# Decoder layer on one core: self-attention values at full width through DRAM, another head order, parts written out, zero-padded maxima rows

## The chip, the cores and the metric

The kernel runs on one core of a Trainium2 chip. The metric is the device time of one execution in microseconds (us). TensorE is PE in the profile (PEld its weight loads), VectorE is DVE, ScalarE is ACT, GpSimd is POOL, SyncE is SP. SP issues every DMA.

## The reference, cut to what matters

Input x has 4 batches of 512 tokens of 128 features. Three layers follow one another, each on a layer norm and each added to x:

```
xq, xk, xv = (x @ w.T for w in (wq, wk, wv))            # 1024 features each
xq, xk, xv = (a.reshape(bsz, 16, seqlen, 64) for ...)   # a plain reshape, no transpose
out = softmax(xq @ xk.T / 8) @ xv ;  x += out.reshape(bsz, seqlen, 1024) @ wo.T
```

Because of the plain reshape a "head" is a block of 32 tokens, and each token gives 16 of its 512 positions of 64 features. So self-attention is 64 independent groups of 32 tokens, each an attention over 512 positions. The second layer is a cross-attention to 77 context tokens with 16 heads of 8 features and a threshold below which scores are masked. The third is a mixture of 8 experts (top 2) and a shared one.

## The kernel before, in words

**Self-attention** (`self_attention`, L159) handles 2048 tokens in 8 parts of 256 tokens (8 groups each). A part is 32 steps k, four for each group (four blocks of 128 positions). Every engine runs the same hand-written step order.

In step k, TensorE (L611) makes the transposed scores of block k+3 (`scores_t_of`, L595: L604 with the keys as weights, L608 adds the key remainders and the row maxima), then the scores of block k+9 (`scores`, L560), used only for the maxima. After each fourth step it multiplies the four probability blocks with the values (`weighted`, L584), sums the totals (L591), and turns the maxima of the group two ahead (`turn_maxima`, L573). VectorE takes the maxima (L426) and divides; ScalarE copies the turned maxima into a row of `q_lo` (`max_row`, L384, four copies, at the start of steps 0, 4, 8 ...), takes the exponentials (L365) and evacuates projections; GpSimd adds up probabilities (L320, L323). L608 of the first block of a group waits for that group's `max_row`.

Between steps stand jobs that project the next part (`JOBS`, L126): the token transposes `xt` after step 1, the output projection `wo` of the part before after step 2 (L554), eight query/key jobs after steps 4 to 18, and the value jobs after steps 20, 24, 28 and 31. Numbers are split in a high and a low part of type fp32r, and a product is three matmuls (high x high, high x low, low x high: L538 to L540). The value job instead uses whole f32 numbers: eight matmuls onto 32 columns each (L548), because the result must lie with position t*16+c in row j*32+t. Its tokens `x_part` are added up by GpSimd (L309), its result goes straight to `vals` (L358).

`for_parts` (L242) writes out part 0 and part 7, and runs parts 1 to 6 as a register loop of three rounds with two parts each.

SP (L251) copies the high queries to the other half of the partitions (`double_queries`, L275) and the high keys to `keys_ones` (`keys_down`, L264), each two DMAs of 64 KB. Both wait for VectorE's remainders (`qk_ready`), and each doubling waits until the one before has landed.

**The head** of self-attention: statistics, transposes, eight query/key jobs in four PSUM banks (`bank_of`, L227, the first three free, then each waits until VectorE has read the job three back), then `START` (L137), an order of scores `s`, value jobs `v`, turned maxima `turn` and transposed scores `st` ahead of step 0.

**Cross-attention** (`cross_attention`, L732) handles 4 batches of 10 chunks. For a chunk, TensorE makes raw scores (L1145 to L1147), VectorE a mask (L1059), TensorE adds the negative maxima as a product over 16 rows (`shift`, L1149: L1153, then L1155 adds the mask), ScalarE takes the exponentials twice, GpSimd the remainder (L874), and TensorE weighs the values (L1168 to L1171). Small preparations of the next batch stand between (L1114 values, L1106 queries, L1122 scores for the maxima, whose reductions are VectorE's L1017).

## Time and profile before

| | us |
|---|---|
| median of 3 runs | 867.07 (866.58 to 869.3) |
| the profiled execution | 867.85 |
| its span, first to last instruction | 866.1 |
| outside the span | 1.75 |
| PE busy | 793.9 (92%) |
| head, up to the first `weighted` | 52.17 |
| mean granted TensorE clock, 1 is 2.4 GHz | 0.956 |

The profile is of one execution. A row of a timeline reads: start in us, duration in us, engine, line, operation, output<-input, shapes, count, and in brackets how long the engine was idle before it and who released it. Matmuls are pipelined: their durations overlap, so what one costs is the distance from its start to the next one's start.

### The profile page before, as it was taken

What the parts mean: (1) busy time and instruction counts of PE and PEld (TensorE: products, weight loads), DVE (VectorE), ACT (ScalarE), POOL (GpSimd) and SP (SyncE); (2) the same over time, 40 slices, a digit from 0 to 9 for tenths busy, and PEclk for the clock granted to TensorE, in tenths of its full rate; (3) what the DMA queues carried; (4) which work ended last, traced back from release to release, by engine and by line L of the source; (5) the groups of instructions that cost most, each with busy time, mean ns of one, the idle gap of its engine ahead of it and who ended that gap; (6) DMA issues with size and microseconds to landing.
All of it is one profiled execution on the core that took longest, in us unless ns stands there. A gap on an engine that the chain in (4) does not pass through costs nothing. (4 is left out here: it accounts for less than half of the span.)

```text
span 866.1 us, 15227 instructions
## 1 busy us (share of the span) xinstructions
PE 793.9 (92%) x4884; PEld 571.9 (66%) x4884; DVE 595.2 (69%) x1388; ACT 446.7 (52%) x925; POOL 362.1 (42%) x300
## 2 busy tenths in 40 slices
PE   2599999999899999899999996799999689999998
PEld 2266576676676675675766556566655578888887
DVE  4679678697497696597795757567686665554544
ACT  3377557476376575475665554255546442222221
POOL 5055545555355455355554555167765121000000
PEclk9699999999999999999999996699999589999999
DMA  4110201202102102002012027300000000000000
GB/s 149 30 46 24 66 16 33 54 19 51 35 19 51 37 20 62 22 19 65 23 28 59 19 56 167 115 0 1 1 1 0 1 0 2 13 1 13 1 13 13
DMA packets 38216, 29.12 MB, mean 34 GB/s; under 512 B 13536, under 2 KB 37344, under 8 KB 38000
## 3 DMA queue, kind: packets, MB, share of 16 engines
q1 hardware_dynamic: 38128, 28.03, 12.8%
q8 instruction: 45, 0.74, 0.4%
q14 instruction: 43, 0.35, 0.1%
HBM read 10.19 MB, written 1.05 MB: 13 GB/s over the span
## 5 line engine op out<-in xcount | busy, mean ns | idle before, releaser
L323 POOL TENSOR_TENSOR p_sum<-p_sum,probs 128x512 f32<-128x512 f32 x128 | 164.3, 1283 | 182.3 <-ACT probs L365 179.1
L426 DVE TENSOR_REDUCE neg_max<-scores 128x1 fp32r<-128x512 f32 x256 | 172.0, 685 | 39.0 <-PE scores L566 36.1
L365 ACT ACTIVATE probs<-scoresT 128x512 f32<-128x512 f32 x256 | 149.7, 598 | 41.3 <-PE scoresT L608 32.0
L584 PE MATMUL out_and_sum<-probs,vals_self 128*64 128x256 f32 x1024 | 124.6, 385 | 0.0
L384 ACT ACTIVATE q_lo<-out_and_sum 1x128 fp32r<-1x128 f32 x256 | 68.6, 268 | 108.4 <-PE out_and_sum L573 101.6
L604 PE MATMUL scoresT<-qk 128*128 128x512 f32 x256 | 114.0, 445 | 6.0 <-issue 5.8
L566 PE MATMUL scores<-qk 128*128 128x512 f32 x256 | 104.4, 410 | 8.8 <-DMA qk<-qk 8.4
L320 POOL TENSOR_TENSOR p_sum<-probs 128x512 f32<-128x512 f32 x64 | 81.7, 1277 | 67.6 <-ACT probs L365 66.7
L608 PE MATMUL scoresT<-q_lo,keys_ones 128*128 128x512 f32 x256 | 103.3, 404 | 6.7 <-ACT q_lo L384 6.1
L1255 ACT ACTIVATE gate<-g 128x512 f32<-128x512 f32 x72 | 43.0, 597 | 118.1 <-PE u L1371 118.1
L1280 DVE TENSOR_TENSOR hidden<-gate,u 128x512 f32<-128x512 f32 x72 | 49.5, 688 | 78.9 <-ACT gate L1255 78.9
L584 PEld LDWEIGHTS out_and_sum<-probs,vals_self 128*64 128x64 f32 x1024 | 67.8, 136 | 49.2 <-issue 16.4
L1384 PEld LDWEIGHTS y<-down,hidden 128*128 128x128 f32 x576 | 74.8, 193 | 9.3 <-issue 4.2
L1384 PE MATMUL y<-down,hidden 128*128 128x128 f32 x576 | 75.5, 277 | 3.8 <-DVE cw L1321 3.8
L874 POOL TENSOR_TENSOR e_lo<-e,e_hi 128x512 fp32r<-128x512 f32 (+1 forms) x40 | 52.1, 1303 | 52.0 <-ACT e_hi L948 52.0
L354 ACT ACTIVATE qk<-projected 64x512 fp32r<-64x512 f32 x120 | 70.6, 588 | 3.1 <-PE projected L540 2.3
L604 PEld LDWEIGHTS scoresT<-qk 128*128 128x128 f32 x256 | 48.7, 190 | 35.0 <-issue 18.3
L566 PEld LDWEIGHTS scores<-qk 128*128 128x128 f32 x256 | 49.3, 193 | 25.8 <-issue 10.0
L454 DVE STREAM_TRANSPOSE turned<-out_and_sum 128x256 f32<-128x256 f32 x64 | 28.8, 450 | 51.1 <-PE out_and_sum L591 50.3
L608 PEld LDWEIGHTS scoresT<-q_lo,keys_ones 128*128 128x128 f32 x256 | 49.2, 192 | 13.9 <-issue 6.3
L441 DVE TENSOR_TENSOR q_lo<-projected,qk 64x256 fp32r<-64x256 f32 x120 | 50.4, 420 | 4.7 <-ACT qk L354 3.0
L947 ACT ACTIVATE e<-scores 128x512 f32<-128x512 f32 (+1 forms) x40 | 23.9, 598 | 52.7 <-PE scores L1155 52.6
(204 smaller groups left out, 1456.2 us busy)
## 6 DMA issues: line engine op xcount, KB each, us to landing
qk<-qk SPq DMA_DIRECT2D x128, 64.0 KB, 2.0
keys_ones<-qk SPq DMA_DIRECT2D x128, 64.0 KB, 2.0
ctx_rep<-in_ctxT SPq DMA_DIRECT2D x4, 616.0 KB, 7.6
up<-in_up SPq DMA_DIRECT2D x2, 1024.0 KB, 6.8
x_res<-in_x SPq DMA_DIRECT2D x4, 256.0 KB, 3.7
down<-in_down SPq DMA_DIRECT2D x1, 1024.0 KB, 9.0
out<-x_res SPq DMA_DIRECT2D x4, 256.0 KB, 2.3
attn<-in_wqT SPq DMA_DIRECT2D x1, 512.0 KB, 5.5
```

The source lines that it names most:

```text
L320: pool.tensor_tensor(total, probs[:, (ml - 1) % PB, :], probs[:, ml % PB, :], ALU.add).then_inc(sum_step, 1)
L323: pool.tensor_tensor(total, total, probs[:, ml % PB, :], ALU.add)\
L354: last = act.activation(qk[slot][own, :, :, h * PAIRS + i, :], made[own], ACT.Copy)
L365: act.activation(probs[:, ml % PB, :], st[:, ml % 2, :], ACT.Exp, scale=DH ** -0.5).then_inc(p_ready, 1)
L384: last = act.activation(row[:, b * P:(b + 1) * P], ov[GT * b:GT * b + 1, (gl + 1) % 2, 0:P], ACT.Copy)
L426: dve.tensor_reduce(neg_max[:, ml // KB % 4, ml % KB * GT:ml % KB * GT + 1], sc[:, ml % 2, :], AX.X, ALU.max, negate=True).then_inc(max_re ...
L566: pe.matmul(sc[:, ml % 2, :], flat(0)[:, b * P:(b + 1) * P], flat(1), start=True, stop=True)\
L584: pe.matmul(ov[DH * odd:DH * odd + DH, gl % 2, 0:HALF], vals[:, gl, b, :], probs[:, (gl * KB + b) % PB, HALF * odd:HALF * odd + HALF], sta ...
L604: pe.matmul(out, keys, flat(0), start=True, stop=False)
L608: pe.matmul(out, keys_ones[:, k // KB % 2, b * P:(b + 1) * P], q_lo[s][:, g_of].rearrange("p c t -> p (c t)"), start=False, stop=True).the ...
L874: pool.tensor_tensor(p_lo[0:r, n % 4], e[0:r, n % 2], p_hi[0:r, n % 4].bitcast(F32), ALU.subtract)\
L1384: last = pe.matmul(down_bank(i)[:, m * D:(m + 1) * D], hidden[:, n % 3, m * P:(m + 1) * P], down[:, chunk, :], start=(c % 2 == 0 and m == ...
```

## The change

1. Values. The value job becomes three fp32r matmuls of 512 columns, 128 tokens by 512 features (`wv_hi`, `wv_lo` are made in the head by ScalarE and GpSimd). ScalarE puts the result in `staged`; SP writes half a part (512 KB) to DRAM (`values_out`) and reads it back in four DMAs of 128 KB into the position layout (`values_in`). `vals` has two slots. TensorE waits for the landed values at steps 3 and 19. The jobs stand after steps 20, 22, 26 and 28.
2. Head. Eight PSUM banks for the eight query/key jobs; key remainders first and half of the query remainders among them, the other four between the first maxima; queries are doubled and keys copied as soon as ScalarE has made the high parts (`hi_ready`, in the steps too), with a semaphore for even and one for odd groups; the first two value jobs ahead of the scores.
3. The parts are written out, with no register loop.
4. Cross-attention. `head_row_r` and `neg_maxT` get 128 rows, of which 112 are zero, so L1153 is a product over 128 rows; GpSimd clears both once.

Removed as well: `x_part`, its semaphore and `whole_tokens`. Moved alone, and not shown below: the two remainders of `rest` now stand in `q_low` and `k_low`.

```diff
-        20: ("v", 0), 24: ("v", 1), 28: ("v", 2), 31: ("v", 3)}
+        20: ("v", 0), 22: ("v", 1), 26: ("v", 2), 28: ("v", 3)}
...
-START = [("s", 0), ("s", 1), ("s", 2), ("s", 3), ("v", 0), ("turn", 0), ("s", 4), ("v", 1), ("s", 5), ("st", 0),
-         ("s", 6), ("st", 1), ("v", 2), ("s", 7), ("s", 8), ("v", 3), ("st", 2), ("turn", 1)]
+EAGER = (0, 1, 4, 5)
+LOW_QUERIES = [0, 1, 4, 5, 6, 7, 2, 3]
+START = [("v", 0), ("v", 1), ("s", 0), ("q", 6), ("s", 1), ("q", 7), ("s", 2), ("q", 2), ("s", 3), ("q", 3), ("turn", 0),
+         ("s", 4), ("v", 2), ("s", 5), ("st", 0), ("v", 3), ("s", 6), ("st", 1), ("s", 7), ("s", 8), ("st", 2), ("turn", 1)]
...
+    wv_hi, wv_lo = sb("wv_hi", [P, C * DH], F32R), sb("wv_lo", [P, C * DH], F32R)
+    staged = sb("staged_vals", [P, 2, KB * 4 * DH], F32)
+    across = t["vals_across"]
-    vals = sb("vals_self", [P, HG, KB, DH], F32)
+    vals = [sb(f"vals_self{s}", [P, HG, KB, DH], F32) for s in range(2)]
...
-            return (pj, ov)[i // 2 % 2][:, i % 2, :]
+            return (sc, st, pj, ov)[i // 2][:, i % 2, :]
...
-        steps(0, 0, False, True)
-        with eng.Fori(0, (PARTS - 2) // 2) as r:
-            steps(r * 2 + 1, 1, True, True)
-            steps(r * 2 + 2, 0, True, True)
-        steps(PARTS - 1, (PARTS - 1) % 2, True, False)
+        for part in range(PARTS):
+            steps(part, part % 2, part > 0, part < PARTS - 1)
...
-                sp.wait_ge(qk_ready, (g // HG + 1) * PAIRS)
+                sp.wait_ge(hi_ready, (g // HG + 1) * PAIRS)
...
             def double_queries(g):
 
-                sp.wait_ge(qk_ready, (g // HG + 1) * PAIRS)
-                if g >= 1:
-                    sp.wait_ge(q_doubled, g * 32)
+                sp.wait_ge(hi_ready, (g // HG + 1) * PAIRS)
+                if g >= 2:
+                    sp.wait_ge(q_doubled[g % 2], g // 2 * 32)
                 for h, own in enumerate(halves):
-                    sp.dma_start(flat_half(g, 0, h, halves[1 - h]), flat_half(g, 0, h, own)).then_inc(q_doubled, 16)
+                    sp.dma_start(flat_half(g, 0, h, halves[1 - h]), flat_half(g, 0, h, own)).then_inc(q_doubled[g % 2], 16)
+
+            def values_out(part, n):
+
+                sp.wait_ge(v_ready, part * 4 + 2 * n + 2)
+                sp.dma_start(across[part, n], staged[:, n, :]).then_inc(vals_written[n], 16)
+
+            def values_in(part, n):
+
+                sp.wait_ge(vals_written[n], (part + 1) * 16)
+                for j in range(4):
+                    source = across[part, n].rearrange("(g t) (j r) -> t g j r", t=GT, j=4)[:, :, j, :]
+                    target = vals[part % 2][j * GT:j * GT + GT, 4 * n:4 * n + 4].rearrange("p g b d -> p g (b d)")
+                    sp.dma_start(target, source).then_inc(vals_landed[n], 16)
 
             sp.wait_ge(ones_ready, 5)
-            for g in range(4):
-                double_queries(g)
+            double_queries(0)
+            double_queries(1)
+            values_out(0, 0)
+            double_queries(2)
+            double_queries(3)
             for g in range(PARTS * HG):
                 keys_down(g)
-                ahead = g - g % HG + 2 * ((g + 2) % HG) + (HG if g % HG >= HG - 2 else 0)
-                if (g + 2) % HG < HG // 2:
-                    for q in (ahead, ahead + 1):
-                        if 4 <= q < PARTS * HG:
-                            double_queries(q)
+                part, gl = g // HG, g % HG
+                if gl >= HG - 2 and part + 1 < PARTS:
+                    double_queries((part + 1) * HG + 2 * (gl - HG + 2))
+                    double_queries((part + 1) * HG + 2 * (gl - HG + 2) + 1)
+                if gl == HG - 1 and part + 1 < PARTS:
+                    values_out(part + 1, 0)
+                if gl == 0:
+                    values_in(part, 0)
+                if gl == 1:
+                    values_out(part, 1)
+                if gl < 2:
+                    double_queries(part * HG + 4 + 2 * gl)
+                    double_queries(part * HG + 5 + 2 * gl)
+                if gl == 2:
+                    values_in(part, 1)
...
+            pool.wait_ge(wv_hi_ready, 1)
+            pool.tensor_tensor(wv_lo[:], wvT[:], wv_hi[:].bitcast(F32), ALU.subtract).then_inc(wv_ready, 1)
...
+            act.wait_ge(wv_loaded, 32)
+            act.activation(wv_hi[:], wvT[:], ACT.Copy).then_inc(wv_hi_ready, 1)
...
-                    wait_for(act, ov_full, part * HG + 2 * i + 2 if not isinstance(part, int) or part >= 0 else 0)
-                    act.activation(vals[:, 2 * i:2 * i + 2, :, :], bank.rearrange("p (g b d) -> p g b d", g=2, b=KB),
+                    wait_for(act, vals_written[i // 2], part * 16 + 16)
+                    by_block = lambda a, order: a.rearrange(f"p ({order}) -> p b j d", j=4, d=DH)
+                    act.activation(by_block(staged[:, i // 2, :], "j b d")[:, i % 2 * 2:i % 2 * 2 + 2], by_block(bank, "b j d"),
...
+            rest(("xt", 0), 0, -1)
+            for i in range(PAIRS):
+                first_low(i, k_low, qk_ready)
+                if i in EAGER:
+                    first_low(i, q_low, first_q_low)
...
-                        pe.wait_ge(x_part_ready, target + 1)
-                    wv = wvT[:].rearrange("p (b j d) -> p b j d", b=KB, j=4)
-                    for e in range(2):
-                        gl = 2 * i + e
-                        for j in range(4):
-                            last = pe.matmul(bank[GT * j:GT * j + GT, e * 256:(e + 1) * 256],
-                                             x_part[:, gl * GT:(gl + 1) * GT], wv[:, :, j, :], start=True, stop=True)
+                    tokens, features = slice(i // 2 * P, i // 2 * P + P), slice(i % 2 * POS, (i % 2 + 1) * POS)
+                    pe.matmul(bank, xT_hi[:, tokens], wv_hi[:, features], start=True, stop=False)
+                    pe.matmul(bank, xT_lo[:, tokens], wv_hi[:, features], start=False, stop=False)
+                    last = pe.matmul(bank, xT_hi[:, tokens], wv_lo[:, features], start=False, stop=True)
...
-                    if k % (2 * KB) == KB - 1:
-                        pe.wait_ge(v_ready, part * (HG // 2) + gl // 2 + 1)
+                    if k % (4 * KB) == KB - 1:
+                        pe.wait_ge(vals_landed[gl // 4], part * 64 + 64)
...
-                    project(job, 0, (qk_ready, job[1] - 3) if job[0] == "qk" else None, -1)
+                    project(job, 0, None, -1)
+            lows = lambda i: LOW_QUERIES.index(i) + 1
             pe.wait_ge(qk_ready, PAIRS)
+            pe.wait_ge(ident_ready, 1)
             pe.wait_ge(ones_ready, 5)
-            pe.wait_ge(ident_ready, 1)
             pe.wait_ge(wv_loaded, 32)
+            pe.wait_ge(wv_ready, 1)
             for kind, i in START:
                 if kind == "s":
+                    if i < 2:
+                        pe.wait_ge(first_q_low, lows(i))
                     scores(i, i, 0)
                 elif kind == "v":
+                    pe.wait_ge(first_q_low, lows(4 + i % 2))
                     project((kind, i), 0, (v_ready, i - 1), -1)
                 elif kind == "turn":
+                    pe.wait_ge(first_q_low, lows(7 - i))
                     turn_maxima(i, i)
-                else:
+                elif kind == "st":
+                    pe.wait_ge(first_q_low, PAIRS)
                     scores_t_of(0, i, 0)
...
-    head_row, head_row_r = t["head_row"], sb("head_row_r", [XH, XF], F32R)
+    head_row, head_row_r = t["head_row"], sb("head_row_r", [P, XF], F32R)
...
-    neg_max, neg_maxT = sb("neg_max2", [P, 4, XH], F32), sb("neg_maxT", [XH, 2, S], F32R)
+    neg_max, neg_maxT = sb("neg_max2", [P, 4, XH], F32), sb("neg_maxT", [P, 2, S], F32R)
...
+            pool.memset(head_row_r[:].bitcast(F32), 0.0).then_inc(rows_cleared, 1)
+            pool.memset(neg_maxT[:].bitcast(F32), 0.0).then_inc(rows_cleared, 1)
...
+            act.wait_ge(rows_cleared, 1)
+            act.activation(head_row_r[0:XH], head_row, ACT.Copy).then_inc(head_row_ready, 1)
...
-                    last = dve.tensor_copy(neg_maxT[:, b % 2, :], pb[0:XH, 0, :])
+                    if b == 0:
+                        dve.wait_ge(rows_cleared, 2)
+                    last = dve.tensor_copy(neg_maxT[0:XH, b % 2, :], pb[0:XH, 0, :])
...
+    t["vals_across"] = nc.dram_tensor("vals_across", (PARTS, 2, P, C * DH), F32, kind="Internal").ap()
```

## Rows read from the trace of the kernel before

**Rows 1.** The page, busy time, share of the span and instructions: TensorE.

```profile
PE 793.9 (92%) x4884; PEld 571.9 (66%) x4884; DVE 595.2 (69%) x1388; ACT 446.7 (52%) x925; POOL 362.1 (42%) x300
```

**Rows 2.** Waits of PE, whole span: us in total, times, longest.

```profile
PE scoresT L608 <- ACT q_lo L384: 6.1, 12, 0.8
PE scoresT L604 <- issue: 5.8, 2, 3.2
PE prepare L1122 <- DVE neg_max L1017: 3.5, 5, 1.1
```

**Rows 3.** Timeline of PE, 96 to 99 us: a value job.

```profile
96.72 0.40 PE L566 MATMUL scores<-qk 128*128 128x512 f32 x1
97.05 1.07 PE L548 MATMUL projected<-wvT,x_part 128*32 128x256 f32 x16
98.05 0.50 PE L604 MATMUL scoresT<-qk 128*128 128x512 f32 x1
98.39 0.39 PE L608 MATMUL scoresT<-q_lo,keys_ones 128*128 128x512 f32 x1
```

**Rows 4.** Timeline of PE, 619 to 621 us: query projection and shift.

```profile
619.13 0.40 PE L1107 MATMUL prepare<-xnT_lo,xwq_hi 128*128 128x512 f32 x1
619.37 0.40 PE L1108 MATMUL prepare<-xnT_hi,xwq_lo 128*128 128x512 f32 x1
619.69 0.49 PE L1153 MATMUL scores<-neg_maxT,head_row_r 16*128 16x512 f32 x1
...
620.58 0.40 PE L1169 MATMUL out_and_sum<-e_hi,vals_lo 104*128 104x512 f32 x1
```

**Rows 5.** Timeline of PE: step 1 of part 1; part 7.

```profile
104.73 0.40 PE L604 MATMUL scoresT<-qk 128*128 128x512 f32 x1
105.93 0.50 PE L608 MATMUL scoresT<-q_lo,keys_ones 128*128 128x512 f32 x1 [0.80 <-ACT q_lo L384]
...
480.37 0.40 PE L604 MATMUL scoresT<-qk 128*128 128x512 f32 x1
481.00 0.50 PE L608 MATMUL scoresT<-q_lo,keys_ones 128*128 128x512 f32 x1 [0.23 <-ACT q_lo L384]
```

**Rows 6.** Timeline of PE: output projections of parts 2 to 5.

```profile
167.18 3.73 PE L554 MATMUL projected<-woT,attn 128*128 128x128 f32 x32
...
230.70 3.73 PE L554 MATMUL projected<-woT,attn 128*128 128x128 f32 x32
...
290.47 3.73 PE L554 MATMUL projected<-woT,attn 128*128 128x128 f32 x32
...
353.43 3.73 PE L554 MATMUL projected<-woT,attn 128*128 128x128 f32 x32
```

**Rows 7.** Timelines of ACT, DVE and PE in the head.

```profile
26.24 1.20 ACT L354 ACTIVATE qk<-out_and_sum 64x512 fp32r<-64x512 f32 x2 [0.32 <-PE out_and_sum L540]
...
42.90 1.28 ACT L365 ACT_TABLE_LOAD   x1
...
31.39 0.42 DVE L442 TENSOR_TENSOR qk<-out_and_sum,qk 64x256 fp32r<-64x256 f32 x1
...
34.60 1.19 PE L566 MATMUL scores<-qk 128*128 128x512 f32 x2 [8.40 <-DMA qk<-qk]
...
39.34 0.48 PE L573 MATMUL out_and_sum<-ident_r,neg_max 128*128 128x128 f32 x1
...
49.90 0.50 PE L608 MATMUL scoresT<-q_lo,keys_ones 128*128 128x512 f32 x1 [0.63 <-ACT q_lo L384]
```

**Rows 8.** Groups by line: maxima; weight loads of L1146.

```profile
L426 DVE TENSOR_REDUCE neg_max<-scores 128x1 fp32r<-128x512 f32 x256 | 172.0, 685 | 39.0 <-PE scores L566 36.1
...
L1146 PEld LDWEIGHTS scores<-q_lo,keys_hi 128*128 128x128 f32 (+1 forms) x40 | 7.7, 191 | 1.8
```

**Rows 9.** DMA issues: KB each, median us to landing.

```profile
wvT<-in_wvT SPq DMA_DIRECT2D x1, 512.0 KB, 7.2
```

**Rows 10.** SP's issues of line 281: ns min/median/max.

```profile
L281 SPq DMA_DIRECT2D qk<-qk x128: 461/585/901, 31.9 to 469.2; - x128
```

56 lines of the change are left out of this document (30 added, 26 removed).

## The prediction

> **What bounds the kernel now.** I read the page first: TensorE is busy 92% of the span, the next engine 69% [rows 1]. Busy matmuls overlap, so I went on to TensorE's timeline and measured from start to start. In the steps of self-attention an ordinary 512-column matmul follows the last every 0.23 us with no gap. Whatever leaves TensorE's queue there shortens the kernel, and what leaves another queue does not. The waits of PE then show the few places where another engine decides: L608 behind ScalarE's copies of the maxima, two waits put down to "issue", and the maxima of cross-attention behind VectorE [rows 2]. Last I read the head's timelines, where ScalarE, VectorE, a DMA and TensorE take turns.
>
> **Part 1, value jobs.** From L566 before a job to L608 behind it 1.67 us pass (96.72 to 98.39) [rows 3]; without a job it would be two distances of 0.23, so a job costs 1.21 us. It has 16 instructions for about a microsecond and some 0.1 us at either end, where the shape of the array changes. Three fp32r matmuls of 512 columns take 3 x 0.235 = 0.70 us (619.13 to 619.37 is one distance) [rows 4]. That saves 0.51 us, 28 times (four jobs in seven parts; the head's are below): 14.3 us. TensorE sees nothing else of the job. ScalarE evacuates as many elements as before. GpSimd loses `x_part`, which hid beside TensorE.
>
> The moved jobs change a stall. L608 at a group's first block needs the copied maxima, and a job after steps 0, 4, 8 ... covers the copies. Today step 1 of each part waits: L604 to L608 is 1.20 us instead of 0.23, because the job after step 31 keeps ScalarE busy too [rows 5]. In part 7, with no job, the same distance is 0.63 [rows 5]. After the change two places per part have no job in front (steps 1 and 25), each losing 0.40 and about 0.15 of restart. Before that was 0.97 and 0.1 once. So 1.1 against 1.07: nothing gained, 0.3 us lost over seven parts. **Part 1 gives 14.0 us.**
>
> The way through DRAM should be hidden. SP's queue is the narrow place: behind the written half (after step 22) stand a wait for the write, four reads, four doublings and two key copies, and these keys are wanted by L608 of step 33. An issue takes 0.59 us [rows 10], ten of them 5.9, and 2 to land: 8 us without the write. The 11 steps last about 1.7 us each (a part of 57.8 us less 3.5 for its output projection, over 32): 18.6 us. So the write may take 10.6 us. The nearest row, 512 KB read beside other loads, landed after 7.2 us [rows 9]. Cost zero, cover 3 us or more. If the cover goes, TensorE waits at step 33, with the exponentials and maxima behind it. The second half goes out after step 28 and is needed at step 19 of the next part.
>
> **Part 2, parts written out.** Output projections start at 167.18, 230.70, 290.47 and 353.43 [rows 6]: 63.52, 59.77 and 62.96 us apart. The two long distances each hold a jump back of the register loop, and there stand the two "issue" waits, together 5.8 us [rows 2]; the rest is the half-clock behind them. Written-out code (parts 0 and 7, the later layers) shows no such wait in steady work. Saved: 3.75 + 3.19 = **6.9 us**; lower bound, if fetching longer code leaves half, 3.5.
>
> **Part 3, head.** ScalarE's last high part ends at 27.44 [rows 7]. Copying 1024 columns of wv in front costs at most 1.2 us (the row's two copies of 512), partly in a gap; I take 0.6, so 28.0. VectorE's last remainder ends at 31.81 [rows 7]; four query pairs fewer (4 x 0.86) and the later start give 29.0 to 29.4. Today the first scores start 2.8 us behind VectorE, waiting for the doubling (34.60) [rows 7]. Then the doubling lands at 28.0 + 2.8 = 30.8, and two value jobs at half clock (6 x 0.43) fill 29.3 to 31.9. Scores start at 32.0. Four maxima of 0.69 [rows 8] and the query remainders between them (0.86 each) make VectorE the bound: the fourth maximum ends near 38.1, and the maxima turn at 38.2, against 39.34 [rows 7]. Behind it ScalarE has two rows of maxima (1.1 each), two value evacuations (0.6 each), three exponentials (0.6 each) and the table load (1.28) [rows 7]: 6.9 us with latencies, 8.4 if TensorE's clock stays at half. L608 of block 4 then runs at 45.1 to 46.6, against 49.90 [rows 7]. Gain 3.3 to 4.8, taken **4.0**. A late landing of `keys_ones`, queued behind the value DMAs, could take 1 to 3 of it.
>
> **Part 4, padded rows.** Around a shift, L1108 to L1169 takes 1.21 us (619.37 to 620.58) for four distances [rows 4]. At 0.23 each it would be 0.92. The excess, 0.29, lies where the matmul over 16 rows begins and ends. Over 128 rows, as its neighbours, it goes: 40 chunks, at most 11.6 us. But 12 chunks (four in each of three batches) hold the maxima's job, where VectorE already makes TensorE wait (3.5 us in five places) [rows 2], and a faster TensorE waits more. I count 28 chunks: **8.1 us**, between 4 and 11.6. The two clears on GpSimd (about 2 us) stand where it waits for ScalarE anyway.
>
> The row that speaks against the last part is this: weight loads of 128 rows last 0.19 us [rows 8] and lie beside the matmul before them, so the padded product pays nothing for its load. The Trainium skill says otherwise ("TensorE: Matmul & The Clock Gate", Part 3, The mechanism): a weight load overlaps a running matmul only when its row group differs. By that rule the full-height load would show; that is a rival below. By the trace it does not hold here.
>
> **Sum.** 14.0 + 6.9 + 4.0 + 8.1 = 33.0 us, against the profiled execution's own 867.85 (0.8 above the median of the runs shown): 834.9, say 835.0.
>
> **Rivals.**
> - *Cross-attention gives nothing* (VectorE and GpSimd are the bound once TensorE is faster, in all chunks). For it: VectorE's waits. Against: chunks without the maxima's job show TensorE without a gap. 835 + 8 = 843. Chance 0.07.
> - *A padded weight load is exposed*, by the rule above: 0.19 of the 0.29 us is paid back in 28 chunks, 5 us: 840. Chance 0.04.
> - *The head gives nothing*, and the written-out code still waits for its instructions: 835 + 4 + 3.5 = 842.5. Chance 0.08.
> - *The round trip comes late* (the other side). The write lands late, SP stands in `values_in`, and the keys queued behind it reach step 33 late. It decides from a write of 10.6 us; each further microsecond costs seven. The gain of 33.0 is used up at 4.7 us more, a write of 15.3 us, twice [rows 9]. With 16.3 us the kernel takes 875. Chance 0.04.
> - *The changed value job is no faster in the steps* (new stalls of half a microsecond a job eat it): 835 + 14 = 849. Chance 0.04.
>
> The forecast's chance is 0.73. The range takes in the bounds: best 14.3 + 6.9 + 4.8 + 11.6 = 37.6, that is 830, widened to 829 for the head; worst within the likely cases, the head and the fetch at their low ends with a part of the padding, 847. Within 0.3% is about what a measurement can tell from no change. Faster 0.94 (all but the late round trip and what I have not seen), same 0.02, slower 0.04.
>
> **What would show it.** Output projections evenly 57.8 us apart, with no "issue" wait of L604; L566 to L608 around a value job 1.16 us; L1108 to L1169 0.92 us; the first `weighted` near 48.2 instead of 52.17; no PE wait on a DMA after the head. A PE wait on the landed values or on `keys_ones` at each part would prove the late round trip; longer waits of L1122 on VectorE the loss in cross-attention.

## The result, and the profile after

The changed kernel takes 844.03 us (median of 4 runs, 841.89 to 845.92), the kernel before on the same chip 868.18 (866.58 to 874.9). The ratio is 0.9707 with a 95% interval of 0.965 to 0.9764. The profiled execution took 844.13 us with a span of 842.3, so the spans differ by 23.8 us; the forecast for the profiled execution was 33.0 less and a time of 835.0. Most executions of the kernel before lie near 868 us (granted clock 0.956 to 0.960) or near 874 (0.945 to 0.949), so its median moves from 867.8 to 873.5 between the rounds below, and I compare two changed kernels by their ratios and by distances in the traces, not by their times alone.

I took checkpoints from TensorE's timeline in both traces, each the start of the same matmul:

| stretch | before | after | gain | forecast |
|---|---|---|---|---|
| head, up to the first `weighted` | 52.17 | 49.99 | 2.18 | 4.0 |
| first `weighted` to the output projection in part 7's steps | 420.64 | 404.66 | 15.98 | 20.9 |
| cross-attention, first raw scores to last `weighted` | 116.00 | 110.10 | 5.90 | 8.1 |
| all that lies between and behind | 277.3 | 277.6 | -0.3 | 0 |

The waits of PE after, the rows that answer to [rows 2], and two new ones of the head:

```profile
PE projected L591 <- DVE qk L467: 5.9, 1, 5.9
PE scoresT L652 <- ACT q_lo L410: 5.2, 21, 0.6
...
PE prepare L1178 <- DVE neg_max L1071: 4.8, 5, 1.5
PE scores L610 <- DVE neg_max L452: 3.8, 9, 1.1
...
PE out_and_sum L617 <- DVE neg_max L452: 2.8, 1, 2.8
```

The two "issue" waits are gone, as forecast, and there is no wait on a DMA. New is L610 behind VectorE's maxima (seven of the nine in the steps, one a part), and L1178 has grown from 3.5 to 4.8 us, in five places before and after. L652 now waits for ScalarE's copies in 21 places instead of 12.

Timeline of PE around the value job behind step 20 of part 0, against [rows 3], and the start of the next scores that needed a maximum:

```profile
81.29 0.40 PE L610 MATMUL scores<-qk 128*128 128x512 f32 x1
81.52 0.39 PE L591 MATMUL projected<-wv_hi,xT_hi 128*128 128x512 f32 x1
81.75 0.40 PE L592 MATMUL projected<-wv_hi,xT_lo 128*128 128x512 f32 x1
81.98 0.39 PE L593 MATMUL projected<-wv_lo,xT_hi 128*128 128x512 f32 x1
82.21 0.39 PE L648 MATMUL scoresT<-qk 128*128 128x512 f32 x1
82.44 0.39 PE L652 MATMUL scoresT<-q_lo,keys_ones 128*128 128x512 f32 x1
...
83.86 0.50 PE L610 MATMUL scores<-qk 128*128 128x512 f32 x1 [0.34 <-DVE neg_max L452]
```

From L610 to L652 1.15 us pass (forecast 1.16, before 1.67): the job is as fast as I said. But at step 22 the scores wait for VectorE.

The shift of cross-attention, timeline of PE, against [rows 4]:

```profile
555.02 0.40 PE L1209 MATMUL scores<-neg_maxT,head_row_r 128*128 128x512 f32 x1
555.26 0.39 PE L1211 MATMUL scores<-mask,ident_b 128*128 128x512 bf16 x1
...
555.72 0.39 PE L1225 MATMUL out_and_sum<-e_hi,vals_lo 104*128 104x512 f32 x1
```

From L1209 to L1211 is one distance (0.24) and to L1225 three (0.70), and an undisturbed chunk takes 1.84 to 1.88 us instead of 2.13 to 2.16. Beside a query projection the four distances that were 1.21 us before ([rows 4]) are 0.91 to 0.93 (forecast 0.92). The rival of an exposed weight load would have left 0.19 of the 0.29 us; the trace shows nothing of it with 128 rows behind 128 rows. The Trainium skill ("TensorE: Matmul & The Clock Gate", Part 3, The mechanism) says that a load overlaps a running matmul only where its row group differs, but the same section also lets a load into the background weight buffer go ahead of running matmuls, and the prediction left that half out.

### The profile page after: what moved, and what is told of

It reads as the page before. It is cut to its first block and busy times, and to the rows that moved or that the text cites. A ratio compares the mean times of both kernels' runs of the same rounds, so it can differ in the third digit from the quotient of the medians.

```text
span 842.3 us, 13146 instructions
## 1 busy us (share of the span) xinstructions
PE 769.8 (91%) x4460; PEld 573.6 (68%) x4468; DVE 600.8 (71%) x1388; ACT 441.2 (52%) x926; POOL 361.0 (43%) x295
## 5 line engine op out<-in xcount | busy, mean ns | idle before, releaser
L391 ACT ACTIVATE probs<-scoresT 128x512 f32<-128x512 f32 x256 | 147.7, 598 | 38.7 <-PE scoresT L652 34.9
L648 PE MATMUL scoresT<-qk 128*128 128x512 f32 x256 | 110.1, 430 | 0.1
L610 PE MATMUL scores<-qk 128*128 128x512 f32 x256 | 104.5, 409 | 4.2 <-DVE neg_max L452 3.8
L652 PE MATMUL scoresT<-q_lo,keys_ones 128*128 128x512 f32 x256 | 103.1, 403 | 5.2 <-ACT q_lo L410 5.2
L379 ACT ACTIVATE qk<-projected 64x512 fp32r<-64x512 f32 x116 | 68.3, 589 | 0.7
L610 PEld LDWEIGHTS scores<-qk 128*128 128x128 f32 x256 | 48.7, 190 | 25.1 <-DVE neg_max L452 14.2
L648 PEld LDWEIGHTS scoresT<-qk 128*128 128x128 f32 x256 | 48.4, 189 | 18.7 <-ACT probs L391 10.9
L652 PEld LDWEIGHTS scoresT<-q_lo,keys_ones 128*128 128x128 f32 x256 | 48.7, 190 | 16.0 <-ACT q_lo L410 14.2
L467 DVE TENSOR_TENSOR qk<-projected,qk 64x256 fp32r<-64x256 f32 x116 | 49.0, 422 | 1.6
L459 DVE TENSOR_TENSOR q_lo<-projected,qk 64x256 fp32r<-64x256 f32 x116 | 48.7, 420 | 1.7
```

The costliest lines, as they stand in the source:

```text
L379: last = act.activation(qk[slot][own, :, :, h * PAIRS + i, :], made[own], ACT.Copy)
L391: act.activation(probs[:, ml % PB, :], st[:, ml % 2, :], ACT.Exp, scale=DH ** -0.5).then_inc(p_ready, 1)
L610: pe.matmul(sc[:, ml % 2, :], flat(0)[:, b * P:(b + 1) * P], flat(1), start=True, stop=True)\
L648: pe.matmul(out, keys, flat(0), start=True, stop=False)
L652: pe.matmul(out, keys_ones[:, k // KB % 2, b * P:(b + 1) * P], q_lo[s][:, g_of].rearrange("p c t -> p (c t)"), start=False, stop=True).the ...
```

## The experiments

Each was timed beside the kernel before on one chip. Ratios are against it; the interval is in brackets. "Part" is the distance of the same `weighted` from one part to the next, "the group of step 20" the distance from the `weighted` product ahead of step 20 to the next one. In the kernels without the register loop, c2 and c3 apart, these repeat from part to part within about 0.1 us, while the intervals of two changed kernels often overlap; so for less than about 1% the parts decide and not the medians.

**u1_written_out**: the kernel before with the parts written out, nothing else.

```diff
-        steps(0, 0, False, True)
-        with eng.Fori(0, (PARTS - 2) // 2) as r:
...
+        for part in range(PARTS):
+            steps(part, part % 2, part > 0, part < PARTS - 1)
```

> The kernel before with the parts written out and nothing else. If the two jumps back of the register loop cost what the distances between output projections said (3.75 and 3.19 us), the kernel takes 6.9 us less, near 861, with all six distances at 59.77 us and no wait of the transposed scores on issue. Rival: longer code is fetched late as well, so that half or less is gained (864 or more) and issue waits stand elsewhere.

858.81 us, 0.9857 [0.9803, 0.9911]; span 856.9, 9.2 less. Parts take 59.48 to 59.54 without exception. The two jumps back gave 4.0 and 3.4 us (from 63.52 and 62.95), slightly more than the 6.9 of the forecast together; some 0.2 came from each other part (59.6 to 59.77 before) and 0.6 from the first batch of cross-attention (27.91 to 27.32). The longer code shows no cost in them.

**u2_padded**: the kernel before with the 128-row shift alone.

```diff
-    head_row, head_row_r = t["head_row"], sb("head_row_r", [XH, XF], F32R)
+    head_row, head_row_r = t["head_row"], sb("head_row_r", [P, XF], F32R)
...
-    neg_max, neg_maxT = sb("neg_max2", [P, 4, XH], F32), sb("neg_maxT", [XH, 2, S], F32R)
+    neg_max, neg_maxT = sb("neg_max2", [P, 4, XH], F32), sb("neg_maxT", [P, 2, S], F32R)
```

> The kernel before with the 128-row maxima product and nothing else. The changed kernel gained 5.9 us between the first raw scores and the last weighted values, not the 8.1 forecast. If that belongs to the padding alone and not to an effect of the other parts, this kernel gains 5 to 6 us (862): the batch without maxima jobs 2.6, the first 2.4, the two between 0 to 1 each. Rival by the rule on weight loads (load exposed): 2 to 3 us in all, and a distance of 1.1 us around the shift. Rival that it is only a coincidence of the shifted start of the stage: another split over the batches.

861.01 us, 0.9887 [0.9828, 0.9946]. From the first raw scores to the last `weighted` it gains 6.6 us. Chunk by chunk (distances of L1145 and its counterpart, second batch, before and u2): 3.56, 2.99, 2.82, 2.47, 2.95, 2.69, 4.10, 3.27, 2.56, 3.76 against 3.58, 2.77, 2.54, 2.25, 2.89, 2.46, 4.18, 3.26, 2.58, 3.74. The four maxima chunks at the end of the row give nothing, as the prediction counted; so do the first of a batch, which starts with the transposes, and the fifth nearly. In u2 these two have waits that the kernel before did not have: 0.23 us for VectorE's `xn` and 0.18 for its `vals`. The ordinary chunks give 0.22 to 0.28, those of the last batch 0.28 each.

**a1_old_steps**: the changed kernel with the value jobs at their old steps.

```diff
-        20: ("v", 0), 22: ("v", 1), 26: ("v", 2), 28: ("v", 3)}
+        20: ("v", 0), 24: ("v", 1), 28: ("v", 2), 31: ("v", 3)}
```

> The changed kernel with the value jobs back at steps 20, 24, 28 and 31. Theory: after the query and key jobs VectorE is behind, and two short value jobs within the group of step 20 let TensorE run into it (that group takes 7.41 us, 6.83 were forecast); one job in it gives VectorE time, and steps 24 and 28 both have a cover for the copies of the maxima, but step 1 waits longer for ScalarE again. A part of 58.1 us instead of 58.45: 2 to 3 us less in all, 841.5. Rival, the moved jobs are right: 2 to 4 us more (847), because step 1 waits 0.97 us as before.

848.97 us, 0.9738 [0.9686, 0.9791]: 1 us a part worse (59.43). That is only 0.1 less than u1 with the old, slower value job (59.52): at the old places the faster job gives next to nothing. The group of step 20 takes 7.42 us with one value job just as with two (7.41). My first theory, that the second job in that group makes the wait, fell; the second job there is free, because it fills a wait. The group that reaches into the next part is slower by 0.67 beside the job itself (11.05, where 9.68 and 0.70 for a job make 10.38): with a job behind step 31 the stall at step 1 is back to its old length, which shows that moving it was worth that.

**a2_less_remainder**: the changed kernel without VectorE's query remainders of the last two query/key jobs of each part (so the scores use old low parts there).

```diff
-                    q_low(i, slot, half)
+                    if i < PAIRS - 2:
+                        q_low(i, slot, half)
                     k_low(i, slot, half).then_inc(qk_ready, 1)
```

> The changed kernel, which leaves out VectorE's query remainders of the last two query/key jobs of each part in the steps (1.7 us of VectorE in a part). Theory, VectorE's debt is what ate the value jobs' gain: the group of step 20 falls from 7.41 to about 6.85 us, the one of step 16 from 7.14 to 7.05, 0.65 us a part, 4.5 us in all, 839.5. Rival, the group of step 20 waits for ScalarE's evacuations or for something else: no change, 844.

838.32 us, 0.9623 [0.9568, 0.9677]. Only the group of step 20 changes: 7.41 to 6.76, the part 58.45 to 57.78. That is what VectorE's debt, the work by which it has fallen behind TensorE, costs: 0.67 us a part. The reason stands in VectorE's timeline of the changed kernel, two groups in a row (the first transpose of a group, its last remainder, then the next group):

```profile
75.15 0.45 DVE L498 STREAM_TRANSPOSE turned<-out_and_sum 128x256 f32<-128x256 f32 x1
...
80.80 0.86 DVE L459 TENSOR_TENSOR q_lo<-projected,qk 64x256 fp32r<-64x256 f32 x2
81.67 0.86 DVE L467 TENSOR_TENSOR qk<-projected,qk 64x256 fp32r<-64x256 f32 x2
82.56 0.45 DVE L498 STREAM_TRANSPOSE turned<-out_and_sum 128x256 f32<-128x256 f32 x1
83.04 0.20 DVE L500 RECIPROCAL inv_sum<-turned 128x8 f32<-128x8 f32 x1
83.16 0.64 DVE L452 TENSOR_REDUCE neg_max<-scores 128x1 fp32r<-128x512 f32 x1
```

VectorE repeats its work every 7.41 us (75.15 to 82.56) and never idles; TensorE repeats its own every 7.06. So VectorE falls 0.35 us further behind with each group of query/key jobs, and the maximum that L610 needs at step 22 ends only just before 83.86.

Part of that debt is the change's own. The change did not only move the remainders of `rest` into `q_low` and `k_low`: it also put both of a job's query remainders ahead of both key remainders, where the kernel before took them by turns. VectorE in u1, the end of two groups in a row:

```profile
69.61 0.45 DVE L451 STREAM_TRANSPOSE turned<-out_and_sum 128x256 f32<-128x256 f32 x1
...
76.01 0.43 DVE L438 TENSOR_TENSOR q_lo<-projected,qk 64x256 fp32r<-64x256 f32 x1
76.36 0.42 DVE L439 TENSOR_TENSOR qk<-projected,qk 64x256 fp32r<-64x256 f32 x1
76.81 0.45 DVE L451 STREAM_TRANSPOSE turned<-out_and_sum 128x256 f32<-128x256 f32 x1
```

There it repeats its work every 7.20 us, with the same subtractions: the second key remainder starts 0.35 us after the query remainder ahead of it (76.01 to 76.36), where in the changed kernel two subtractions of one kind take 0.86. Over four groups that is 0.8 us more debt. By these rows (an estimate; no run takes the old order back) the maximum of step 22 ends 4.8 us after the group's `weighted` in u1 and 5.5 in the changed kernel, and TensorE without a wait would want it at 5.1, so with the old order this wait might not have come at all.

**b2_less_remainder**: the same remainders left out in `u1_written_out`.

```diff
-                        dve.tensor_tensor(q_lo[slot][lower, :, at, :], half[own, 0], q_hi, ALU.subtract)
+                        if i < PAIRS - 2 or isinstance(part, int) and part < 0:
+                            dve.tensor_tensor(q_lo[slot][lower, :, at, :], half[own, 0], q_hi, ALU.subtract)
```

> The kernel of u1_written_out (before, with the parts written out alone), and without VectorE's query remainders of the last two query/key jobs of each part (it leaves out two subtractions per job, so the low parts of the scores' queries are old ones). My theory after a2_less_remainder: in the changed kernel VectorE is behind after the query/key jobs, and the maximum that the scores of step 22 need is the last in line, 0.7 us a part; in the kernel before, the same debt was covered by the slower value job (1.2 us instead of 0.7). Then here the group of step 20 stays within 0.1 us of the 6.70 of u1_written_out, and the kernel is at 858 to 859, ratio 0.985. The rival (the remainders cost TensorE time wherever they stand, for instance through reads of PSUM that it is writing): the gain of a2_less_remainder comes here too, 0.5 to 0.7 us a part, 854 to 855.

858.69 us, 0.9866 [0.9805, 0.9926], against 858.81: nothing. The group of step 20 goes from 6.70 to 6.62. A smaller debt was there before (7.20 us a group against 7.06), and the slower value job covered it. How much of the changed kernel's wait comes from the faster job and how much from the new order of the remainders, b2 does not separate.

**a5_three_writes**: the changed kernel with each half of the values written three times, and waited for three times.

```diff
-                sp.dma_start(across[part, n], staged[:, n, :]).then_inc(vals_written[n], 16)
+                for copy in (t["spare_a"], t["spare_b"], across):
+                    sp.dma_start(copy[part, n], staged[:, n, :]).then_inc(vals_written[n], 16)
```

> The changed kernel with each staged half of the values written three times, twice to spare buffers in DRAM ahead of the real one, and every wait for the write counts all three. It triples the bytes written and adds two issues to SP's queue at each half (about 1.2 us). My forecast gave the way through DRAM a cover of 10.6 us for the write. If that holds, the kernel is unchanged, within 1 us of 844, and TensorE shows no wait for a DMA after the head (up to 0.5 us in the head, where the values are written at 33.4 and the later doublings stand behind them). The rival (the cover is thin, a microsecond or two): TensorE waits at step 33 of each part and at the half weighted products, 1 to 3 us a part, 851 to 865.

846.58 us (842.75 to 847.38), 0.9693 [0.964, 0.9746]; the changed kernel had 0.9707. In the steps nothing changes: parts 1 to 5 take 58.42 to 58.43. Part 0 alone is 0.9 longer, with one wait for `keys_ones` of 0.8 us, where the head's values and copies stand in one queue. The round trip has cover for three writes. (The median is 2.6 higher, and the intervals can't tell; the profiled execution is 3.3 us longer, and 3.2 of it lies behind cross-attention, 199.2 us against 196.0, where the edit changes nothing.)

**a3_remainders_first**: the changed kernel with four query remainders ahead of the first maxima in the head.

```diff
-START = [("v", 0), ("v", 1), ("s", 0), ("q", 6), ("s", 1), ("q", 7), ("s", 2), ("q", 2), ("s", 3), ("q", 3), ("turn", 0),
+START = [("v", 0), ("v", 1), ("q", 6), ("q", 7), ("q", 2), ("q", 3), ("s", 0), ("s", 1), ("s", 2), ("s", 3), ("turn", 0),
```

> The changed kernel with one line other: in the head VectorE's query remainders 6, 7, 2 and 3 stand ahead of the first four maxima instead of between them. My theory: VectorE stood idle for 3.45 us ahead of the first maximum (from its last key remainder at 29.80 to 33.24), because the doubled queries and two value jobs at half clock came first; four remainders of 0.86 us fill that gap, the turned maxima come near 36.4 instead of 38.9, and the first weighted starts 2 to 2.5 us earlier, near 47.7. The kernel is then at 841.5 to 842. The rival: what ScalarE has after the turn (copies of maxima, value evacuations, the table load, exponentials) is bound by TensorE's half clock behind the stall and not by when the turn comes; a shorter stall is given back there, less than 1 us in all, 843.5.

842.19 us, 0.965 [0.96, 0.9701]. VectorE in the changed kernel, then in a3:

```profile
28.05 1.75 DVE L467 TENSOR_TENSOR qk<-out_and_sum,qk 64x256 fp32r<-64x256 f32 x4
33.24 0.69 DVE L452 TENSOR_REDUCE neg_max<-scores 128x1 fp32r<-128x512 f32 x1 [3.45 <-PE scores L610]
33.96 0.86 DVE L459 TENSOR_TENSOR q_lo<-out_and_sum,qk 64x256 fp32r<-64x256 f32 x2
...
38.07 0.69 DVE L452 TENSOR_REDUCE neg_max<-scores 128x1 fp32r<-128x512 f32 x1
```

```profile
29.09 1.74 DVE L459 TENSOR_TENSOR q_lo<-out_and_sum,qk 64x256 fp32r<-64x256 f32 x4
30.86 1.74 DVE L459 TENSOR_TENSOR q_lo<-scoresT,qk 64x256 fp32r<-64x256 f32 x4
32.63 2.58 DVE L452 TENSOR_REDUCE neg_max<-scores 128x1 fp32r<-128x512 f32 x4
```

The gap of 3.45 us is filled, the turn comes at 35.36 instead of 38.91, and the first `weighted` at 46.55 instead of 49.99. (Of the other kernels, those with the head of the change have it at 48.35 to 49.32, c3 and c4, with this head, at 47.13 and 47.23.) But then 2.5 us are given back, in a stretch that the edit doesn't touch: the second and third chunk of cross-attention's first batch take 3.65 and 2.81 us instead of 2.10 and 1.84. Stretches of that place in a3 (time, then the busy columns; the number after the last (x) is the granted clock of TensorE):

```profile
535.00:537.00 2.00, 2.00 (x9) 1.71 (x8) 0.83 (x3) 0.83 (x1) 0.00 (x0) 0.50 0.00 0
537.00:539.00 2.00, 2.00 (x10) 1.69 (x10) 1.10 (x2) 0.00 (x0) 0.00 (x0) 0.50 0.00 0
539.00:541.00 2.00, 2.00 (x7) 1.53 (x6) 0.22 (x1) 1.09 (x2) 0.34 (x1) 0.51 0.00 0
541.00:543.00 2.00, 2.00 (x13) 1.51 (x11) 0.53 (x1) 0.90 (x2) 0.95 (x1) 1.00 0.00 0
```

TensorE resumed at 531.42 in a3 and was busy from there, yet the clock stood at its lower level (1.2 GHz, as before the pause) until 540.9. In the changed kernel it resumed at 534.88 and had the upper one (2.4 GHz) from 539.1. Why it came back after 4.2 us in the one and 9.5 in the other no run here separates; it is the rival of this experiment in another place.

**a6_narrow_maxima**: the changed kernel with cross-attention's maxima taken over 8 of each head's 77 keys (it leaves out the rest).

```diff
-                        last = dve.tensor_reduce(neg_max[:, i, heads], bank(banks[c])[:, 0:w].rearrange("p (h k) -> p h k", k=XK),
+                        last = dve.tensor_reduce(neg_max[:, i, heads], bank(banks[c])[:, 0:w].rearrange("p (h k) -> p h k", k=XK)[:, :, 0:8],
```

> The changed kernel with the maxima of cross-attention taken over the first 8 of 77 keys of each head (it leaves the other keys out of the maximum, so VectorE reads a tenth of the elements there). Two readings of why the padded rows gave 5.9 us and not 8.1: the chunks that hold the maxima's job are bound by VectorE, then 3 to 6 us go here and the waits of the shift's product on the maxima vanish (839 to 841); or the loss is in the first chunks of each batch, where VectorE normalizes tokens beside GpSimd, and in TensorE's own queue, then under 1.5 us go here (842.5 to 844).

830.63 us, 0.9522 [0.9474, 0.9569]: far more than either reading allowed. The lines of VectorE's maxima (groups by line), in the changed kernel and in a6:

```profile
L1071 DVE TENSOR_REDUCE neg_max<-prepare 128x6 f32<-128x462 f32 (+1 forms) x42 | 21.9, 576 | 2.4 <-PE prepare L1178 2.3
```

```profile
L1071 DVE TENSOR_REDUCE neg_max<-prepare 128x6 f32<-128x48 f32 (+1 forms) x42 | 5.8, 192 | 2.9 <-PE prepare L1178 2.9
```

The four maxima chunks of a batch take 2.99, 2.39, 2.29, 3.47 instead of 4.17, 3.26, 2.58, 3.73: 2.6 us in each of two batches. The first batch's maxima stand before any chunk, on the path, and give 2.7 there; another 1.8 are in its first chunk (2.03 for 3.83), where the granted clock was 1.00 and not 0.50, and 0.5 in the rest of the batch. 1.6 came from the head, where nothing differs (below), and 1.1 from a collision that did not happen. So in those chunks VectorE sets the pace, mostly without one long wait of TensorE to show it: the waits on `neg_max` add up to only 4.8 us.

The collision: in the changed kernel the first chunk of the second batch takes 4.63 us, in u2 3.58. All four instructions of L111 there, the changed kernel and then u2 (min, median, max in ns):

```profile
L111 DVE TENSOR_SCALAR xn<-x_res,early x4: 336/407/1391, 560.1 to 561.0; 128x128 f32<-128x128 f32 x4
```

```profile
L111 DVE TENSOR_SCALAR xn<-x_res,early x4: 335/336/469, 578.7 to 579.6; 128x128 f32<-128x128 f32 x4
```

The one of 1391 ns stands beside this instruction of GpSimd in the changed kernel; in u2 GpSimd came second and was the longer one:

```profile
561.08 1.26 POOL L927 TENSOR_TENSOR e_lo<-e,e_hi 128x512 fp32r<-128x512 f32 x1 [0.57 <-ACT e_hi L1002]
```

```profile
579.71 1.41 POOL L877 TENSOR_TENSOR e_lo<-e,e_hi 128x512 fp32r<-128x512 f32 x1 [0.57 <-ACT e_hi L952]
```

TensorE waits 1.29 us for it. The Trainium skill ("SBUF — State Buffer", Who interferes with whom) says that the two engines share a pair of ports under an exclusive lock, that a `tensor_scalar` can hold it, and that whichever comes second blocks. The trace agrees that one of the two blocks: 1391 is 336 and most of GpSimd's 1.26 us. Which of them came first it does not tell: by the recorded starts VectorE's began 0.05 to 0.06 us ahead in both kernels, and yet it is the long one in one of them and GpSimd's in the other. It appears in the changed kernel, a1, a5, c2 and c3 and not in u1, u2, a2, a3, a6, c1 or c4, as the two instructions happen to fall.

**c1_job_between**: the changed kernel with a value job between the query/key jobs (the head keeps its order of jobs).

```diff
-JOBS = {1: ("xt", 0), 2: ("wo", 0), **{4 + 2 * i: ("qk", i) for i in range(PAIRS)},
-        20: ("v", 0), 22: ("v", 1), 26: ("v", 2), 28: ("v", 3)}
+JOBS = {1: ("xt", 0), 2: ("wo", 0), **{s: ("qk", i) for i, s in enumerate((4, 6, 8, 10))},
+        12: ("v", 0), **{s: ("qk", i + 4) for i, s in enumerate((14, 16, 18, 20))}, 22: ("v", 1), 26: ("v", 2), 28: ("v", 3)}
```

> The changed kernel with the first value job of each part at step 12, between four query/key jobs at 4, 6, 8, 10 and four at 14, 16, 18, 20; the others at 22, 26, 28 as in the change. In the changed kernel VectorE repeats its work every 7.40 us in the groups with two query/key jobs, TensorE every 7.06, so VectorE falls 0.34 us further behind with each group, over four groups 1.4 us, and TensorE stands for it at steps 19 and 22. A value job in the middle spares VectorE four remainders, 1.7 us, so it is level again. My theory: the group of step 20 loses the 0.5 to 0.7 us a part that a2_less_remainder gained by leaving work out, here with nothing left out; a part takes 57.7 to 57.9 instead of 58.45, the kernel 839 to 840. The rival (it is the place of the eighth query/key job, late and close to the group's maxima, that costs): with that job at step 20 the same wait comes back there or at the doubling of the queries, the part stays at 58.3 to 58.6 and the kernel at 844.

848.06 us, 0.9764 [0.9724, 0.9804]: worse. The waits of PE in c1:

```profile
PE scores L611 <- DMA qk<-qk: 8.9, 7, 1.3
...
PE scores L611 <- DVE neg_max L453: 1.5, 2, 1.1
```

VectorE's waits in the steps are gone, as meant (those two are the head's). But the eighth query/key job now stands at step 20, and the doubled queries that L611 needs at step 22 land 1.25 us late. The rival came true in the place that it named, and cost more than it said: the group of step 20 takes 8.57.

**c2_spread_jobs**, and **c3_both**, which adds a3's head. Against c1:

```diff
-        12: ("v", 0), **{s: ("qk", i + 4) for i, s in enumerate((14, 16, 18, 20))}, 22: ("v", 1), 26: ("v", 2), 28: ("v", 3)}
+        12: ("v", 0), **{s: ("qk", i + 4) for i, s in enumerate((14, 16, 18, 20))}, 24: ("v", 1), 28: ("v", 2), 30: ("v", 3)}
```

> As c1_job_between, with the last three value jobs at 24, 28 and 30 instead of 22, 26 and 28, so that every step 4, 8 ... 28 has a job behind it that covers ScalarE's copies of the maxima; step 1 alone is left without one. My theory (the two stalls of 0.4 to 0.6 us that the prediction counted for steps 1 and 25): the one at step 25 goes, the one at step 1 stays as it is, and a part takes 57.2 to 57.4; the kernel 835 to 837. The rival: the job at step 30 keeps ScalarE busy when the copies for step 1 are due, as the one at 31 did, and what step 25 gives is lost at step 1; the part stays at that of c1_job_between.

> c2_spread_jobs with the head of a3_remainders_first (four query remainders ahead of the first maxima). The two lie in different stretches, so they should add: the time of c2_spread_jobs less 2 to 2.5 us, 833 to 835, with the first weighted near 46.6. The rival: TensorE's clock after the setup of cross-attention comes back later, as in a3_remainders_first, where the second and third chunk of the first batch took 3.65 and 2.81 us instead of 2.10 and 1.84; then the gain in the head is given back there and it is at the time of c2_spread_jobs.

859.74 us, 0.9885 [0.9843, 0.9928], and 854.71, 0.9832 [0.9789, 0.9876]. Both theories missed, by some 20 us: they counted neither the doubling's wait, which these two kernels share with c1, nor a fall of the clock in the steps. The group of step 24 takes 6.33 in some parts and 7.6 to 8.0 in most (six of seven in c2, four of seven in c3). Timeline of PE in part 1 of c2, and its stretches:

```profile
144.13 0.49 PE L649 MATMUL scoresT<-qk 128*128 128x512 f32 x1 [0.67 <-ACT probs L392]
144.47 0.40 PE L653 MATMUL scoresT<-q_lo,keys_ones 128*128 128x512 f32 x1
146.17 0.47 PE L611 MATMUL scores<-qk 128*128 128x512 f32 x1 [1.31 <-DMA qk<-qk]
146.57 3.60 PE L629 MATMUL out_and_sum<-probs,vals_self 128*64 128x256 f32 x16
```

```profile
144.00:146.00 2.00, 0.73 (x2) 0.30 (x2) 1.93 (x5) 1.17 (x3) 1.26 (x1) 1.00 0.32 76
146.00:148.00 2.00, 1.83 (x9) 1.04 (x11) 0.99 (x2) 0.00 (x0) 1.27 (x1) 0.64 0.45 108
148.00:150.00 2.00, 2.00 (x12) 1.06 (x10) 0.00 (x0) 0.00 (x0) 0.00 (x0) 0.51 0.44 106
```

Without a value job behind step 22, a wait for ScalarE of 0.67 precedes the 1.31 for the DMA; TensorE is busy 0.73 of 2 us, and then the granted clock falls to its lower level for about 3.5 us: 16 matmuls take 3.60 instead of 1.95. In c1 the value job fills that place, the same DMA wait stands alone, and the clock stays up in all seven parts. In c2 and c3 the same two waits stand in all 14 parts, and the clock fell in ten of them and held in four; what decides between those no run shows. Where the clock held, the cover at step 25 gave 0.4 (6.33 against 6.72 in c1) and the further job at steps 28 to 31 took 0.4, so the part is at 59.33, as in c1. c3 gained 2.05 us on c2 in the head (first `weighted` at 47.13 and 49.18) and has two such parts fewer, at 1.6 us each.

**c4_late_remainder**: a3 with the eighth job's query remainder moved to step 21, and the second value job at step 24, where it also waits for that remainder (`q_late`).

```diff
-        20: ("v", 0), 22: ("v", 1), 26: ("v", 2), 28: ("v", 3)}
+        20: ("v", 0), 24: ("v", 1), 26: ("v", 2), 28: ("v", 3)}
...
-                    q_low(i, slot, half)
+                    if i < PAIRS - 1:
+                        q_low(i, slot, half)
...
+                    if k == 21 and has_next:
...
+                        q_low(PAIRS - 1, 1 - slot, last_pair).then_inc(q_late, 1)
```

> a3_remainders_first (the better head) with two edits in the steps. The query remainder of the eighth query/key job (two subtractions, 0.86 us of VectorE) moves from behind that job to step 21, past the maximum that TensorE waits for at step 22, and with it nothing is left out; the value jobs stand at 20, 24, 26 and 28, so step 25 has its cover again and no key or query reaches its doubling later. c1_job_between showed that VectorE's debt can be removed without leaving work out, but that the doubling of the queries then came 1.3 us late, so here no query/key job moves. My theory: the group of step 20 takes 6.3 to 6.6 us instead of 7.41 (the wait for the maximum shrinks or moves to step 23), the two groups behind it together 13.0 to 13.1 as today, so the part takes 57.4 to 57.7 and the kernel 5 to 7 us less than a3_remainders_first, 835 to 837. The rival: TensorE simply meets the same debt one step later, because the group now has one value job less to fill the time; the group takes 7.1 to 7.4, and the kernel stays at 840 to 842.

834.76 us (833.47 to 837.72, 6 runs), 0.9585 [0.9542, 0.9627], with the whole computation done: faster than the changed kernel. Its interval and a3's (0.96 to 0.9701) overlap, and there the part decides, 57.59 against 58.43. Timeline of PE at steps 22 and 23, where 83.86 waited before:

```profile
80.58 0.40 PE L616 MATMUL scores<-qk 128*128 128x512 f32 x1
80.96 0.50 PE L654 MATMUL scoresT<-qk 128*128 128x512 f32 x1
81.29 0.40 PE L658 MATMUL scoresT<-q_lo,keys_ones 128*128 128x512 f32 x1
81.67 0.47 PE L616 MATMUL scores<-qk 128*128 128x512 f32 x1
82.08 1.95 PE L634 MATMUL out_and_sum<-probs,vals_self 128*64 128x256 f32 x16
```

Step 22's scores follow at once, step 23's come some 0.15 us late (0.38 after L658 instead of 0.23). The group takes 6.55 (expected 6.3 to 6.6), the part 57.59 (57.4 to 57.7). The groups of steps 24 and 28 stay at 6.74 and 6.32, though the first of them now holds a job more: step 25 has its cover. The first `weighted` is at 47.23. The steps give 7 x 0.83 = 5.8 us against a3; the medians are 7.4 apart, and the first batch of cross-attention is 2.7 shorter than a3's, since the clock came back early there, with 0.7 lost in the head.

## Why the prediction was right, and where its terms were off

The time is inside the range and 9 us above the forecast. All four parts gave something, and no rival happened as a whole. Three of them gave it by the mechanism named; the first, the largest, gave half of its sum, and most of that came from a term that I had put at nothing. By its steps:

- **Value job, 0.51 us each**: right in size (1.15 against 1.16 us from L610 to L652) and wrong as a sum. Written out, a part took 59.52 us; after, 58.45: 1.07 x 7 = 7.5 us and not 14.0. The step that failed is the sentence that TensorE sees nothing else of the job. I costed VectorE only in the head and never added up its work for a group of steps: 7.41 us against TensorE's 7.06. Before, it took 7.20 a group and the 1.21 us jobs covered the debt (b2: nothing to gain there); with the 0.7 us jobs and the change's own 0.2 us more a group it costs 0.67 us a part, 4.7 in all (a2; c4 gets 0.86 a part with all the work done, partly through the job's place). The rival "no faster in the steps" had the right kind of mechanism, and close to half of its 14 us came true (6.5).
- **What is left of the value jobs**, some 0.25 us a part (1.8 in all), is assigned by no experiment. The profile shows a place for it: the group of step 28, with one job in both kernels, fell from 6.63 to 6.32 and not by 0.51. In the changed kernel the last transposed scores of that group start 0.36 us after the matmul ahead of them instead of 0.22, because ScalarE, which copies maxima, evacuates the job and takes exponentials from the turn on, has not yet read their bank. Their weight load in part 1:

```profile
214.78 0.19 PEld L648 LDWEIGHTS scoresT<-qk 128*128 128x128 f32 x1 [0.40 <-ACT probs L391]
```

- **Moved jobs, -0.3 us**: the stalls were read rightly (L648 to L652 takes 0.61 us at steps 1 and 25), the balance was not. With VectorE behind, the second job in the group of step 20 is free, which I did not see, and the move gave 1 us a part (a1): nearly all that the steps gained over u1.
- **Round trip hidden**: right. The write took 3.0 us from issue to landing and not the 7.2 of the nearest row, and writing three times as much changes nothing in the steps (a5). The doubling of the queries in the same queue is what has no slack: a query/key job two steps later costs 1.25 us at once (c1).
- **Written out, 6.9 us**: right in kind and too small; alone it gave 9.2 of the span, 7.4 of it at the two jumps.
- **Head, 4.0 us**: 2.2 in the profiled execution. The place was right (VectorE the bound, maxima and remainders by turns), and the working put the first scores at 32.0 (they began at 32.58) and the turn at 38.2 (38.91). The term that was mis-sized is the chain behind the turn: 6.9 to 8.4 us to L652 of block 4, which measured 8.8 (38.91 to 47.72; I had said 45.1 to 46.6). What I did not draw from the working: VectorE stood idle for 3.45 us ahead of the first maximum, which a3 fills. The rest is spread: in profiled executions in which the head was that of the change, the first `weighted` began at 48.35 (a6), 48.63 (a2), 49.18 (c2), 49.27 (a5), 49.29 (a1), 49.32 (c1) and 49.99, so 2.2 was the low end and 2.9 is the middle.
- **Padded rows, 8.1 us**: 6.6 alone, 5.9 in the changed kernel. The count of chunks was the error, not the 0.29: the eight maxima chunks of the second and third batch gave nothing as said, those of the first gave 0.8, but the first chunk of a batch and the fifth gave next to nothing, because TensorE then waits for VectorE there (0.23 and 0.18 us in u2). One more microsecond was lost to VectorE and GpSimd meeting in L111.

## What to carry to other kernels

Before a job on the bound engine is made faster, add up the work of every other engine, group by group, for one period of the steps. VectorE was at 102% of TensorE's time in four groups running and at 105% after the change; such an engine builds up a debt there and pays it off in the groups behind, and shortening the jobs in those groups takes the time to pay away. No wait of TensorE in the steps for VectorE showed it in the profile of before. A new order of the same instructions can change their time too: compare the period in the two traces. Such a debt is paid by moving work past the moment that matters, not by moving what a DMA behind it depends on; c4 did the first and c1 the second. A wait of 1.3 us cost only its own length where it stood alone; where it came right behind another it was followed, in ten of 14 parts, by a fall of the granted clock that cost some 1.6 us more.

## What the runs showed of the hardware that I had not expected

- A jump back of the register loop cost TensorE 3.4 to 4.0 us here, and the written-out code of six more parts showed no cost (parts of 59.48 to 59.54 us).
- Behind two waits of about 0.67 and 1.3 us, one soon after the other, the granted clock fell to 1.2 GHz for about 3.5 us in ten of 14 parts (c2, c3); behind one of 1.25 to 1.3 us alone it did not in seven of seven (c1).
- TensorE, busy all the time after a pause, got 2.4 GHz back after 4.2 us in one execution and after 9.5 us in another, in code that is the same.
- A VectorE `tensor_scalar` of 128x128 took 1391 instead of 336 ns beside one GpSimd instruction, which began 0.05 us after it.
- Four VectorE subtractions of 64x256 took 1.66 us with query and key remainders by turns (u1) and 1.76 with two of a kind in a row, each to the start of the next instruction.
